# Loads in order of need and paced along the chunks of a retention and FFN kernel

### What does this kernel compute?

```python
def reference(x, Wq, Wk, Wv, Wg, Wo, gn_weight, w_gate, w_up, w_down):
    xn = layernorm(x)                                   # x: 16 x 2048 x 1024, float32
    q, k = rotary(xn @ Wq), rotary(xn @ Wk)             # 4 heads of 256
    v, g = xn @ Wv, silu(xn @ Wg)                       # 4 heads of 512
    o = chunk_retention(q * 256 ** -0.5, k, v, gamma)   # a recurrence along each sequence
    s = (rmsnorm(o) * gn_weight * g) @ Wo
    wg, wu, wd = (w.astype(float32) / 127 for w in (w_gate, w_up, w_down))   # int32 in memory
    f = (silu(xn @ wg.T) * (xn @ wu.T)) @ wd.T          # hidden size 3072
    return x + s * silu(f)
```

### What does the change do?

The retention stage of the first sequence is rearranged. Eight x buffers lie where Wo is kept later (xa), and x tiles are normalized with the small LayerNorm columns of two or four tiles in one instruction (ln0_chain); odd tiles are normalized on ScalarE. Block 0 does its v and g groups before q and k, and a v or g group waits for its own x tile only. The cos and sin tables come in four pieces. The weights of heads 1 to 3, Wo, the casts of the integer gate and up weights, and half of Wd are each issued by GpSimd after a given chunk (pace), in both sequences where they occur in both. Wd is cast straight into SBUF, without the copy in memory. The stores to og_sp have four staging buffers instead of two. Wo is scaled in the second stage of the first sequence.

```diff
     nl_sb = new("nl_sb", 2 * 4, F32)
     nr_sb = new("nr_sb", 4 * 4, F32)
     xnT = new("xnT", KC * T, BF16)
-    wo_sb = new("wo_sb", 16 * D, BF16)
+    o_wo = take(32768)
+    wo_sb = at("wo_sb", 16 * D, BF16, o_wo)
+    xa = at("xa", 8 * D, F32, o_wo)
     r1 = take(24576)
     wgu = at("wgu", 6 * 2048, BF16, r1)
     r2 = take(49152)
...
     ropeA = at("ropeA", 1024, BF16, z2)
     ropeB = at("ropeB", 1024, BF16, z2 + 2048)
     og = at("og", 2 * 512, BF16, z2 + 4096)
-    ogst = at("ogst", 2 * 512, BF16, z2 + 6144)
+    st0 = at("st0", 4 * 12, F32, z2 + 6144)
+    mv0 = at("mv0", 4 * 2, F32, z2 + 6400)
+    nl0 = at("nl0", 20, F32, z2 + 6464)
     z3 = take(4096)
+    ogst = at("ogst", 4 * 512, BF16, z3)
     ox = [at("ox0", D, F32, z3), at("ox1", D, F32, z2), at("ox2", D, F32, z2 + 4096)]
     z4 = take(4096)
     g2 = at("g2", D, F32, z4)
...
 
     def consts():
         c = S["const"]
-        for o_, i_ in ((idm_sb, idm_d), (sml_sb, sml_d), (gn_sb, gn_d),
-                       (cos_sb, cos_d), (sin_sb, sin_d)):
+        for o_, i_ in ((idm_sb, idm_d), (sml_sb, sml_d), (gn_sb, gn_d)):
             t_const[0] = dma(SP, c, o_[:, :], i_[:, :])
+
+    cs_tok = [None] * NB
+
+    def cs_load(n):
+        for o_, i_ in ((cos_sb, cos_d), (sin_sb, sin_d)):
+            cs_tok[n] = dma(SP, S[f"cs{n}"], o_[:, n * 512:(n + 1) * 512], i_[:, n * 512:(n + 1) * 512])
 
     def rsqrt16(lane, sem, tok, v, y, a, z):
 
...
         xl_free[b] = t3
         return t3
 
+
+    xa_tok, xa_free = [None] * 8, [None] * 8
+
+    def xa_load(t):
+        q = t % 8
+        SP.wait(xa_free[q])
+        xa_tok[q] = dma(SP, S[f"xa{q}"], xa[:, q * D:(q + 1) * D], x_d[t * 128:(t + 1) * 128, :])
+
+    st_last = [None] * 4
+
+    def ln0_stats(t):
+        c = t % 4
+        xs = xa[:, (t % 8) * D:(t % 8 + 1) * D]
+        DVE.wait(xa_tok[t % 8], st_last[c])
+        DVE.do(lambda e: e.bn_stats(out=st0[:, c * 12:c * 12 + 6], in_=xs[:, 0:512]))
+        t0 = DVE.do(lambda e: e.bn_stats(out=st0[:, c * 12 + 6:c * 12 + 12], in_=xs[:, 512:1024]), sDVE)
+        DVE.wait(t0)
+        st_last[c] = DVE.do(lambda e: e.bn_aggr(out=mv0[:, c * 2:c * 2 + 2],
+                                                in_=st0[:, c * 12:c * 12 + 12]), sDVE)
+
+    def ln0_chain(c0, m):
+
+        v, y, z, a, nb = (nl0[:, o + c0:o + c0 + m] for o in (0, 4, 8, 12, 16))
+        mv = mv0[:, 2 * c0:2 * (c0 + m)].rearrange("p (t w) -> p w t", w=2)
+        DVE.wait(st_last[c0 + m - 1])
+        t = DVE.do(lambda e: e.tensor_scalar(out=v, in0=mv[:, 1, :], scalar1=256.0, scalar2=256.0 * EPS,
+                                             op0=ALU.mult, op1=ALU.add), sDVE)
+        DVE.wait(t)
+        t = DVE.do(lambda e: e.tensor_scalar(out=y.bitcast(I32), in0=v.bitcast(I32), scalar1=-0.5,
+                                             scalar2=MAGIC, op0=ALU.mult, op1=ALU.add), sDVE)
+        for p, q, k in ((y, z, -3.0), (z, y, -12.0)):
+            DVE.wait(t)
+            t = DVE.do(lambda e, p=p: e.tensor_mul(out=a, in0=p, in1=p), sDVE)
+            DVE.wait(t)
+            t = DVE.do(lambda e: e.tensor_mul(out=a, in0=a, in1=v), sDVE)
+            DVE.wait(t)
+            t = DVE.do(lambda e, p=p, q=q, k=k: e.scalar_tensor_tensor(out=q, in0=a, scalar=k, in1=p,
+                                                                       op0=ALU.add, op1=ALU.mult), sDVE)
+        DVE.wait(t)
+        return DVE.do(lambda e: e.scalar_tensor_tensor(out=nb, in0=mv[:, 0, :], scalar=-1.0, in1=y,
+                                                       op0=ALU.mult, op1=ALU.mult), sDVE)
+
+    def ln0_apply(t, t_chain):
+        c, b = t % 4, t % 2
+        xs = xa[:, (t % 8) * D:(t % 8 + 1) * D]
+        dst = xn[:, b * D:(b + 1) * D]
+        if b == 0:
+            DVE.wait(t_chain, xn_free[b])
+            tok = DVE.do(lambda e: e.tensor_scalar(out=dst, in0=xs, scalar1=mv0[:, c * 2:c * 2 + 1],
+                                                   scalar2=nl0[:, 4 + c:5 + c],
+                                                   op0=ALU.subtract, op1=ALU.mult), sDVE)
+        else:
+            ACT.wait(t_chain, xn_free[b])
+            tok = ACT.do(lambda e: e.activation(out=dst, in_=xs, func=AF.Identity, scale=nl0[:, 4 + c:5 + c],
+                                                bias=nl0[:, 16 + c:17 + c]), sACT)
+        xa_free[t % 8] = tok
+        st_last[c] = tok
+        return tok
+
     def ln_trans(s, t, t_norm):
         b = t % 2
         PE.wait(t_const[0], t_norm, free["X"])
...
         src = X[:, :].rearrange("p (k t) -> p k t", k=KC)
         t_ev = ACT.do(lambda e: e.copy(out=dst, in_=src), sACT)
         free["X"] = t_ev
-        xn_tok[(s, t // 4)] = t_ev
+        xn_tok[(s, t // 4)] = xn_tile[(s, t)] = t_ev
 
 
     def group(mm, *toks):
...
         A3 = ropeA[:, :].rearrange("p (d t) -> p d t", d=2)
         B3 = ropeB[:, :].rearrange("p (d t) -> p d t", d=2)
         dst = BL[sl][which]
-        DVE.wait(t_const[0], t_ev, rope_last[0])
+        DVE.wait(cs_tok[n], t_ev, rope_last[0])
         DVE.do(lambda e: e.tensor_mul(out=A3, in0=er, in1=c_))
         t1 = DVE.do(lambda e: e.tensor_mul(out=B3, in0=er, in1=s_), sDVE)
         eraw_free[which] = t1
...
         w = WB[wi][which]
         t0 = n * 512 + cc * 128
         r, tok = group(lambda k: (xnT[:, k * T + t0:k * T + t0 + 128], w[:, k * 512:(k + 1) * 512]),
-                       w_tok[(s, h, which)], xn_tok[(s, n)])
+                       w_tok[(s, h, which)], xn_tile[(s, 4 * n + cc)])
         dst = BL[sl][which][:, cc * 512:(cc + 1) * 512]
         if which == 2:
             ACT.wait(t_const[0], tok, blk_free[sl]["v"])
...
             self.s = s
             self.m, self.kt, self.u, self.o, self.st, self.sq, self.og, self.ogt, self.r = (
                 {} for _ in range(9))
-            self.store = [None, None]
+            self.store = [ox_free[0]] * 4
             self.og_room = ox_free[2]
 
         def where(self, i):
...
             if cc == 3:
                 for w in "qkv":
                     blk_free[sl][w] = self.o[i]
+            for f in paced.get((self.s, i), ()):
+                f()
 
         def gate(self, i):
             h, c, bi, cc, sl = self.where(i)
...
                                       idm_sb[:, 0:128])
                 return ins
             self.ogt[i] = PE.do(tr, sPE)
-            ACT.wait(self.ogt[i], self.store[i % 2])
-            t_ev = ACT.do(lambda e: e.copy(out=ogst[:, b:b + 512], in_=X[:, 0:512]), sACT)
+            q = i % 4
+            ACT.wait(self.ogt[i], self.store[q])
+            t_ev = ACT.do(lambda e: e.copy(out=ogst[:, q * 512:(q + 1) * 512], in_=X[:, 0:512]), sACT)
             free["X"] = t_ev
             SP.wait(t_ev)
-            self.store[i % 2] = dma(SP, S[f"ogs{i % 2}"],
-                                    og_sp[self.s * NCH + c, :, h * 512:(h + 1) * 512], ogst[:, b:b + 512])
+            self.store[q] = dma(SP, S[f"ogs{q}"], og_sp[self.s * NCH + c, :, h * 512:(h + 1) * 512],
+                                ogst[:, q * 512:(q + 1) * 512])
 
         def slot(self, j):
 
             i, part = j // 3, j % 3
+            if self.s == 0 and j < 4:
+                if j == 1:
+                    self.at_kt(0)
+                elif j == 2:
+                    self.upd(0)
+                    self.at_kt(1)
+                elif j == 3:
+                    self.out(0)
+                    self.upd(1)
+                return
             if part == 0:
                 if 0 <= i - 2 < 64:
                     self.og_t(i - 2)
...
                     self.out(i)
 
 
-    def w_load(s, h):
+    w_src = ((wq_d, "wq"), (wk_d, "wk"), (wv_d, "wv"), (wg_d, "wg"))
+
+    def w_load(s, h, which):
         wi = (0, 1, 2, 1)[h]
-        nm = "ABC"[wi]
-        for which, (src, p) in enumerate(((wq_d, "wq"), (wk_d, "wk"), (wv_d, "wv"), (wg_d, "wg"))):
-            POOL.wait(w_use[wi])
-            w_tok[(s, h, which)] = dma(POOL, S[p + nm], WB[wi][which][:, :], src[h, :, :])
+        src, p = w_src[which]
+        POOL.wait(w_use[wi])
+        w_tok[(s, h, which)] = dma(POOL, S[p + "ABC"[wi]], WB[wi][which][:, :], src[h, :, :])
 
     pc_tok = [None] * 4
-    pcd_tok = [None]
-
-    def precast():
-        for m in range(HM):
-            q = m // 6
-            dma(POOL, S[f"pc{q}"], wgu_bf[m, :, 0:1024], fgw_d[m, :, :])
-            pc_tok[q] = dma(POOL, S[f"pc{q}"], wgu_bf[m, :, 1024:2048], fuw_d[m, :, :])
-        for q in range(12):
-            pcd_tok[0] = dma(POOL, S["pcd"], wd_bf[:, q * 2048:(q + 1) * 2048], fdw_d[:, q * 2048:(q + 1) * 2048])
+
+    def precast(m, up):
+        q = m // 6
+        pc_tok[q] = dma(POOL, S[f"pc{q}"], wgu_bf[m, :, up * 1024:(up + 1) * 1024], (fgw_d, fuw_d)[up][m, :, :])
 
     wo_tok = [None]
 
-    def wo_load():
-        for q in range(4):
-            wo_tok[0] = dma(POOL, S["wo0"], wo_sb[:, q * 4096:(q + 1) * 4096], wo_d[:, q * 4096:(q + 1) * 4096])
+    def wo_load(q):
+        POOL.wait(*xa_free)
```

(116 more changed lines are left out.)

### Where does the old version spend its time?

How to read it: one execution, slowest core, us unless ns; L and a number is a source line. 1 busy time by engine, 2 the same in 40 slices (tenths; PEclk the granted TensorE clock), 3 DMA queues, 4 the chain that set the end, 5 groups by cost and what they waited for, 6 DMA issues and landing times.

```text
span 2246.2 us, 30600 instructions; the slowest of 8 cores (2223.0 to 2246.2 us)
## 1 busy us (share of the span) xinstructions
PE 2109.0 (94%) x10576; PEld 987.8 (44%) x10576; DVE 721.3 (32%) x1208; ACT 601.3 (27%) x1145; POOL 296.9 (13%) x884
## 2 busy tenths in 40 slices
PE   0846789999999999999999999999999999999998
PEld 0323334444444444444444444444444444444444
DVE  2644234444413213223123444444421111111111
ACT  0322334444310111111102454445421010110110
POOL 1073123222200000000001222222210000000000
PEclk9987989999999999999999999999999999999999
DMA  9949994022362342443546000302154243252322
GB/s 189 187 78 109 92 118 106 20 78 76 137 210 97 134 158 94 164 155 107 175 126 137 20 20 22 76 22 92 61 200 152 81 169 119 93 183 79 122 94 75
DMA packets 80647, 248.48 MB, mean 111 GB/s; under 512 B 9200, under 2 KB 25712, under 8 KB 76656
## 3 DMA queue, kind: packets, MB, share of 16 engines
q1 hardware_dynamic: 66672, 198.28, 25.9%
q0 software_dynamic: 13824, 48.24, 15.5%
HBM read 261.17 MB, written 52.43 MB: 140 GB/s over the span
## 4 chain that ended last, share of the span: by engine, by line
PE 87%; DMA 8%; POOL 2%; DVE 2%; issue 1%; ACT 0%; DVEq 0%; POOLq 0%; ACTq 0%; SPq 0%
PE R L289 55%; PE U L602 15%; PE OA L621 10%; DMA og_sp<-ogst 4%; DMA xl<-x 3%; PE OA L441 2%; PE U L411 2%; PE X L481 1%; PE OA L436 1%; POOL wgu_bf L194 1%; POOL wo_sb L537 1%; PE X L393 1%; PE R L376 1%; PE X L268 0%; POOL wd_bf L194 0%
## 5 line engine op out<-in xcount | busy, mean ns | idle before, releaser
L289 PE MATMUL R<-xnT,wgu 128*128 128x512 bf16 x3072 | 668.6, 379 | 0.3
L289 PEld LDWEIGHTS R<-xnT,wgu 128*128 128x128 bf16 x3072 | 299.7, 98 | 359.0 <-issue 0.7
L602 PE MATMUL U<-wd_sb,hT 128*128 128x512 bf16 x1536 | 336.7, 379 | 0.0
L574 DVE TENSOR_TENSOR hT<-sg,R 128x512 bf16<-128x512 bf16 x192 | 131.8, 688 | 497.8 <-PE R L289 496.6
L565 ACT ACTIVATE sg<-R 128x512 bf16<-128x512 f32 x192 | 114.6, 597 | 530.5 <-PE R L289 527.3
L602 PEld LDWEIGHTS U<-wd_sb,hT 128*128 128x128 bf16 x1536 | 150.0, 98 | 179.3
L621 PE MATMUL OA<-wo_sb,ogl 128*128 128x512 bf16 x1024 | 226.2, 379 | 0.0
L421 DVE SCALAR_TENSOR_TENSOR S<-S,U 128x1024 bf16<-128x1024 bf16 x112 | 136.7, 1221 | 229.9 <-PE U L411 229.8
L629 DVE TENSOR_TENSOR g<-g,OA 128x1024 f32<-128x1024 f32 x32 | 39.1, 1222 | 435.1 <-PE OA L621 435.1
L621 PEld LDWEIGHTS OA<-wo_sb,ogl 128*128 128x128 bf16 x1024 | 100.2, 98 | 120.8
L613 ACT ACTIVATE g<-U 128x1024 f32<-128x1024 f32 x32 | 32.7, 1023 | 426.8 <-PE U L602 426.8
(11 more groups left out here) (79 smaller groups left out, 1918.4 us busy)
## 6 DMA issues: line engine op xcount, KB each, us to landing
wgu<-wgu_bf SPq DMA_DIRECT2D x192, 512.0 KB, 3.5
xl<-x SPq DMA_DIRECT2D x32, 512.0 KB, 4.3
og_sp<-ogst SPq DMA_DIRECT2D x128, 128.0 KB, 1.9
ogl<-og_sp SPq DMA_DIRECT2D x32, 512.0 KB, 4.7
ox<-x SPq DMA_DIRECT2D x32, 512.0 KB, 5.2
out<-ox SPq DMA_DIRECT2D x32, 512.0 KB, 2.9
wgu_bf<-fgw POOLq DMA_DIRECT2D x24, 256.0 KB, 56.5
wgu_bf<-fuw POOLq DMA_DIRECT2D x24, 256.0 KB, 58.2
```

The lines of the kernel that those rows point to most:

```text
L289: ins = e.matmul(ring[r][:, :], l, m, start=(k == 0), stop=(k == KC - 1))
L574: t_ev = DVE.do(lambda e: e.tensor_mul(out=hT[:, m * 512:(m + 1) * 512], in0=sg[:, g0:g0 + 512], in1=ring[r][:, :]), sDVE)
L602: ins = e.matmul(U[:, n * 512:(n + 1) * 512], hT[:, k * 512 + tt * 128:k * 512 + (tt + 1) * 128], wd_sb[:, k * D + n * 512:k * D + (n + 1) ...
```

### How fast was the old version?

| what | before |
|---|---|
| median of 3 runs (lowest to highest) | 2240.64 us (2235.01 to 2291.52) |
| the profiled execution: time, span of its slowest core | 2248.13 us, 2246.2 us |
| busy in the span: PE, DVE, ACT, POOL | 2109.0, 721.3, 601.3, 296.9 us |
| spans of the eight cores | 2223.0 to 2246.2 us |
| mean granted TensorE clock of the cores | 0.981 to 0.987 |
| bytes counted at the DMA queues | 248.48 MB, of them 48.24 MB in the casting queue (q0) |

### Did it help?

Run time went down by 2.6%.

The kernel became faster: the ratio of its time to that of the kernel before is 0.9742, with a 95% interval from 0.9707 to 0.9777. The runs took 2182.0, 2178.29 and 2180.1 us after, 2240.64 and 2235.01 us before, so about 58 us are gone.

The account below looks back on a forecast made before the run. TensorE was taken to bound all but the beginning; 87 us of idle time and 10 us from the clock, 97 less, gave 2149 us for this core, 2146 us in the median, between 2122 and 2186 eight times in ten.

Parts of the forecast that it names:

- 87 us of TensorE's idle time saved: Whole run: of TensorE's 137 us of idle time 50 would remain, so 87 us saved.
- the middle of the first retention stage: From 130 to 320 us: TensorE loses 66.5 us to GpSimd's scaling of Wo, its cast issues and 18 us stores.
- Another 10 us from the clock.: Second stretch, granted clock 0.82: 618 matmuls at 0.183 us would take 113 us instead of 123.5, another 10 saved.
- TensorE starts about 18 us in and loses 20 more in block 0.: Start: TensorE begins about 18 us in, then loses some 20 us in block 0 while remaining weights and x tiles arrive.
- After that about 12 us of idle time are left in the whole run.: After block 0: about 12 us of TensorE idle time left, making 50 of the 137 in all.
- The base: Span of 2246.2 us from which 97 was taken: 2149 us for this core, some 2146 in the median.
- The strongest way to the other side: Paced casts keep stores at 18 us, GpSimd's issuing delays norm steps; with waits and lower clock, back to about 2240 us.

### Why was the prediction right about the place and wrong about the size?

The forecast was a sum: 87 us of TensorE's idle time saved and 10 us from its clock, 97 us for the longest core, and 2146 us in the median. That is about 95 us less than the median of 2240.64 us; measured were about 58 (ratio 0.9742). The time of 2180 us lay near the upper end of the range, and the direction was right.

The main cause is the middle of the first retention stage, and it came out as argued. GpSimd had scaled Wo for 20.7 us and then issued 60 casts in a row, so its norm steps came 51 us late and TensorE stood for 41.2 us; the casts in flight slowed the stores of 128 KB to 15.7 us in the median, and TensorE stood another 21.7 us behind them. With only the casts issued one to a chunk and the scaling moved, and all else as before, the kernel took 2175.9 us (ratio 0.9705, 0.9673 to 0.9736), as large a gain as that of the whole change (0.9707 to 0.9777). TensorE's idle time from 130 to 320 us is 1.7 us in the changed kernel, from 66.5. The page "DMA: Bandwidth & Descriptors" of the Trainium skill, section "Queues, rings and completion order", states that each DMA engine takes turns between the queues, a packet at a time. By that rule a store takes turns with the queue of casts as long as any cast is under way, and the traces agree in direction: 15.7 us in the crowd, 2.1 us with the casts paced. How large the delay should be does not follow from it.

The terms of the sum, one by one:

- "Another 10 us from the clock." Right: TensorE's busy time fell by 10.7 us for the same matmuls. The granted clock of the middle stretch rose from 0.82 to 1.00; in the kernel before, the group of eight matmuls after the wait of 41.2 us had run at the lower of the two levels, 3.41 us where the next took 1.74 us.
- "TensorE starts about 18 us in and loses 20 more in block 0." Near in the sum, and by luck: TensorE idled for 37.5 us up to 72 us and for some 40 us to the end of block 0 at 79.6 us, as it started 9 us later than forecast and then lost some 6 us less. It started at 26.6 us, as the wait for the constants ended only then: they stood behind the first x tiles in SyncE's queue, beside the weights of the first head, with the DMA engines at a share of 0.99 from 2 to 27 us, and the last of them, 2 KB, took 23.1 us. In the kernel before, too, TensorE's first wait, 35.1 us, had ended with the constants; the forecast had charged the x tiles and not the constants. Issuing the constants first was not tried. The start as a whole was worth little: up to 130 us the idle time is 52.8 us, from 62.1.
- "After that about 12 us of idle time are left in the whole run." This is the step that failed: 44 us were left (15.3 from 72 to 130 us, 1.7 to 320 us, 27.2 past 400 us). The largest piece is one that the change itself brought in. Half of the weight Wd, cast straight into SBUF, is issued one cast after each of four chunks, 768 KB each, on top of a gate or up cast of 256 KB, and the casts came 6 to 7 us apart but took up to 21.7 us to land; the other half is issued as four casts in a row. In the first crowd, with six reads of gate and up weights just ahead of it, a store took 37.6 us, and TensorE stood for 10.4 us; beside the second four casts the reads came late, and TensorE waited 9.3 us for them. With nothing but these eight casts drawn apart the kernel took 2164.0 us (ratio 0.9653), and the idle time past 400 us fell from 27.2 to 12.1 us, against 8.2 in the kernel before. The same mechanism that the forecast charged to the kernel before, a crowd of casts beside other transfers, was at work in the new one, and it was not looked for there. The other piece, 15.3 us up to 130 us, fell to 10.8 when the LayerNorm of those blocks was moved ahead of its transposes (the time, 2177.1 us, does not tell it from the change); the rest is open.
- The base. The sum was taken from the longest core of an execution of 2248.13 us and lowered by 3 us for the median; that execution lay 7.5 us over it. The spans differ by 65.7 us, the medians by 58. These 8 us and the 32 us of idle time (82 left where the sum had 50) make up the difference between the sum of 97 and the result.

The strongest way to the other side, that paced casts would still hold up the stores, did not happen in the middle: with two staging buffers and paced casts TensorE waited 0.3 us behind the stores. Past 400 us, as told, it did. Four staging buffers alone, with the burst left as it was, brought 2213.2 us (ratio 0.9870): they hide slow stores, and the long wait for GpSimd stays. Moving the scaling alone brought 2229.0 us (ratio 0.9941), some 12 us less and not the 20.7 us that the scaling takes. The burst then began 20 us earlier, and in the mean of the cores TensorE's wait behind the stores rose from 15.1 to 18.6 us, which is a part of the difference; the rest is open.

### What carries over to other kernels?

Before a sum is taken, ask of every engine that does small steps on the path what else stands in its order: a job of 20 us and 60 issues of half a microsecond cost 41 us here, though GpSimd was busy for only 13% of the run. Issue bulk transfers one by one along the work that they run beside, all of them, and no faster than they land: eight casts of 768 KB, four issued 6 to 7 us apart on top of others and four in a row, took back 16 to 20 us, by the times and by the ratios. And when a change moves traffic, look at what it will meet in its new place as hard as at what it leaves.

### What was not expected of the hardware?

In the changed kernel a store of 128 KB took from 1.7 to 37.6 us, by what was under way beside it: four staging buffers covered stores of 14.5 us in the median in the kernel before, and not this one. Freeing an engine earlier can bring its traffic earlier too: 20.7 us of scaling taken away from GpSimd gave only some 12 us, and some 4 us went to longer waits behind the stores. A transfer of 2 KB, the last of the constants, took 23.1 us in the first microseconds, and TensorE, which waited for it, started at 26.6 us.
